# Second token chunk's residual rows and third chunk's attention outputs loaded into a finished key buffer

### What is the reference?

```python
mod = silu(condition) @ Wada + bada
sh_a, sc_a, gt_a, sh_m, sc_m, gt_m = jnp.split(mod, 6, axis=1)
xm = layernorm(x, g1, be1) * (1.0 + sc_a[:, None, :]) + sh_a[:, None, :]
x = x + gt_a[:, None, :] * causal_attention(xm, Wqkv, Wproj, bproj)
xm = layernorm(x, g2, be2) * (1.0 + sc_m[:, None, :]) + sh_m[:, None, :]
h = gelu(xm @ W1 + b1, approximate=False)
x = x + gt_m[:, None, :] * (h @ W2 + b2)
```

### Which lines change?

Three pieces of data move into the second key buffer, whose 512-column quarters are used up one after the other in the last group, as causal attention goes to ever earlier keys: the third chunk's outputs (`o_in`, and its high and low parts) and the second chunk's residual rows (`xs_c[1]`); the normalised rows `xn` of the later stage get the fourth quarter. The load of the residual rows is issued at the start of the last query chunk's preparation, after query chunk 1's steps, and the load of the third chunk's outputs after query chunk 2's steps; both were issued after the last step's scores. GpSimd adds the gated bias to the second chunk's residual rows at the last four steps of the last group, one 128-row tile at a step, where it did so after attention. ScalarE makes the third chunk's high part ahead of the first square root instead of after it. TensorE waits for the low parts of chunk 0 one by one. The maxima's small tiles and weight tiles of the MLP change their places.

```diff
@@ -113,26 +113,27 @@
             with ExitStack() as staged:
                 return [staged.enter_context(nc.sbuf_tensor(name, shape, dt)) for name, shape, dt in parts]
 
+        self.maxima_end = self.MROW * QC * 2 + self.MROW * 2 + 2 * P * 2
+        self.part = sb("part", [P, 2, self.MROW, QC])
+        self.mcol = sb("mcol", [P, 2, self.MROW])
+        self.m_hi = sb("m_hi", [self.MROW, 2, P], F32R)
+        self.m_lo = sb("m_lo", [self.MROW, 2, P], F32R)
         self.w_raw, self.ada, _, self.st_v, self.xs = over(
             ("w_raw", [P, KT, 3 * D], F32), ("ada", [P, KT, 2 * D], F32), ("rest_of_qx", [P, 4 * CH], F32),
             ("st_v", [P, TT, D], F32), ("xs", [P, 2, TT, D], F32))
         self.mod_raw, self.mod_acc = over(("mod_raw", [P, KT, KT, D], F32), ("mod_acc", [P, KT, BATCH, D], F32))
         at = over(*((f"{n}{b}", [P, KT, D], F32R) for b in range(BATCH) for n in ("p_hi", "p_lo")),
-                  *((n, [P, KT, CH], F32R) for n in ("o_lo0", "o_hi0", "under_x0", "o_lo1", "o_hi1", "o_lo2", "o_hi2")))
+                  *((n, [P, KT, CH], F32R) for n in ("o_lo0", "o_hi0", "under_x0", "o_lo1", "o_hi1")))
         self.p_hi, self.p_lo = at[0:4:2], at[1:4:2]
-        self.o_hi, self.o_lo = [at[5], at[8], at[10]], [at[4], at[7], at[9]]
+        self.o_hi, self.o_lo = [at[5], at[8]], [at[4], at[7]]
         at = over(*((n, [P, KT, D], F32) for n in ("under_p_hi0", "p_full0", "under_p_hi1", "p_full1", "o_in0", "under_o_hi0", "x0",
-                                                   "o_in1", "under_o_hi1", "o_in2", "under_o_hi2", "x1")))
-        self.p_full, self.o_in, self.xs_c = at[1:4:2], [at[4], at[7], at[9]], [at[6], at[11]]
+                                                   "o_in1")))
+        self.p_full, self.o_in, self.xs_c = at[1:4:2], [at[4], at[7]], [at[6]]
         _, self.p_raw = over(("under_p_raw", [P, 6, KT, D], F32), ("p_raw", [P, KT, D], F32))
         self.k_st = sb("k_st0", [P, GH, SEQ], F32R)
         self.qx_st = sb("qx_st", [P, 2, GH, CH], F32R)
         self.v_sb = sb("v_sb0", [P, KEYT, P])
         self.q_st = sb("q_st", [P, 2, GH, CH], F32R)
-        self.part = sb("part", [P, 2, self.MROW, QC])
-        self.mcol = sb("mcol", [P, 2, self.MROW])
-        self.m_hi = sb("m_hi", [self.MROW, 2, P], F32R)
-        self.m_lo = sb("m_lo", [self.MROW, 2, P], F32R)
         self.v_stored = ctx.enter_context(nc.semaphore("a_v_stored"))
 
 
@@ -926,7 +927,17 @@
         def sem(name):
             return K.sems.enter_context(nc.semaphore(name))
 
+        with ExitStack() as staged:
+            split = staged.enter_context(nc.sbuf_tensor("k_split1", [P, GH, SEQ], F32R))
+        with ExitStack() as staged:
+            whole = staged.enter_context(nc.sbuf_tensor("k_whole1", [P, GH, SEQ], F32))
         k_st = [E.k_st, sb("k_st1", [P, GH, SEQ], F32R)]
+        quarter = [slice(c * CH, (c + 1) * CH) for c in range(QC)]
+        E.o_hi.append(split[:, :, quarter[0]])
+        E.o_lo.append(split[:, :, quarter[1]])
+        E.o_in.append(whole[:, :, quarter[1]])
+        E.xs_c.append(whole[:, :, quarter[2]])
+        E.xn_c = whole[:, :, quarter[3]]
         qx_st, q_st = [E.qx_st[:, 0, :, :], E.qx_st[:, 1, :, :], sb("qx_st2", [P, GH, CH], F32R)], E.q_st
         v_sb = [E.v_sb, sb("v_sb1", [P, KEYT, P])]
         prob = sb("prob", [P, BUF, GH, CH])
@@ -1124,6 +1135,8 @@
                     load_x(0, K.x0_loaded)
                 steps_done(g, 1)
                 store_m_load_q(g, 3)
+                if not more:
+                    load_x(1, K.x1_loaded)
                 store_o(g, 1)
                 stored_o(g, 1)
                 if more:
@@ -1134,12 +1147,10 @@
                 else:
                     steps_done(g, 2)
                     load_o(1)
+                    load_o(2)
                 store_o(g, 2)
                 stored_o(g, 2)
                 if not more:
-                    steps_done(g, QC - 1)
-                    load_o(2)
-                    load_x(1, K.x1_loaded)
                     store_o(g, QC - 1)
 
             def load_o(n):
@@ -1198,9 +1209,17 @@
                         add(g, s - 1, more)
                     if not more and 0 <= s - FIRST_LOW < KT:
                         o_low(0, s - FIRST_LOW)
+                    if not more and s >= L.NS - TT:
+                        with_bias(s - L.NS + TT)
                 if not more:
                     for t in range(KT):
                         o_low(1, t)
+
+            def with_bias(s):
+                pool.wait_ge(K.x1_loaded, 16)
+                pool.wait_ge(gbias_ready, 1)
+                pool.wait_ge(K.xb_ready, TT)
+                nc.gpsimd.tensor_tensor(E.xs_c[1][:, s, :], K.gbias[:, 0, :], E.xs_c[1][:, s, :], ALU.add).then_inc(K.xb_ready, 1)
 
             def o_low(n, t):
                 pool.wait_ge(o_hi_ready, KT * n + t + 1)
@@ -1471,10 +1490,10 @@
                 if s == t == 0:
                     pe.wait_ge(p_hi_ready, 2)
                     pe.wait_ge(p_split, 1)
-                    pe.wait_ge(o_hi_ready, KT)
-                    pe.wait_ge(o_lo_ready, KT)
                 if t == 0:
                     pe.wait_ge(mx_free, item_count(g, i))
+                if s == 0:
+                    pe.wait_ge(o_lo_ready, t + 1)
                 for k, (a, c) in enumerate(terms(E.o_hi[0][:, t, cols], E.o_lo[0][:, t, cols], E.p_hi[0][:, t, :], E.p_lo[0][:, t, :])):
                     ins = nc.tensor.matmul(out[:, :], a, c, start=(t == 0 and k == 0), stop=(t == KT - 1 and k == 2))
                 if t == KT - 1:
@@ -1551,15 +1570,17 @@
         TILE = [P, KT, CH]
 
         o_hi, o_lo, o_in, xs = E.o_hi, E.o_lo, E.o_in, E.xs_c
-        _, xn, y = over(("kept", [P, 12, KT, D], F32), ("p_xn", [P, TT, D], F32), ("p_y", [P, 2, KT, CH], F32))
-        g_hi, g_lo, w1_hi3, w1_lo3, xr, w2_hi3, w1_hi2, *at = over(
-            ("m_g_hi", TILE, F32R), ("m_g_lo", TILE, F32R), ("w1_hi3", TILE, F32R), ("w1_lo3", TILE, F32R), ("m_xr", TILE, F32),
-            ("w2_hi3", TILE, F32R), ("w1_hi2", TILE, F32R), *((f"{n}1", TILE, F32R) for n in ("w1_lo", "w1_hi", "w2_lo", "w2_hi")),
-            *((f"{n}2", TILE, F32R) for n in ("w1_lo", "w2_hi", "w2_lo")), ("w2_lo3", TILE, F32R))
+        sb("under_maxima", [P, E.maxima_end])
+        xn = E.xn_c
+        _, y = over(("kept", [P, 13, KT, D], F32), ("p_y", [P, 2, KT, CH], F32))
+        g_hi, g_lo, w1_hi3, w1_lo3, w2_lo1, w2_hi1, w1_hi2, w1_lo1, w1_hi1 = over(
+            *((n, TILE, F32R) for n in ("m_g_hi", "m_g_lo", "w1_hi3", "w1_lo3", "w2_lo1", "w2_hi1", "w1_hi2", "w1_lo1", "w1_hi1")))
+        _, xr, w2_hi3, w1_lo2, w2_hi2, w2_lo2, w2_lo3 = over(
+            ("under_xr", [P, 9, KT, CH], F32), ("m_xr", TILE, F32), *((n, TILE, F32R) for n in ("w2_hi3", "w1_lo2", "w2_hi2", "w2_lo2", "w2_lo3")))
         sb("shared", [P, 15, KT, CH])
         first = [sb(f"{n}0", TILE, F32R) for n in ("w1_hi", "w1_lo", "w2_hi", "w2_lo")]
-        w1_hi, w1_lo = [first[0], at[1], w1_hi2, w1_hi3], [first[1], at[0], at[4], w1_lo3]
-        w2_hi, w2_lo = [first[2], at[3], at[5], w2_hi3], [first[3], at[2], at[6], at[7]]
+        w1_hi, w1_lo = [first[0], w1_hi1, w1_hi2, w1_hi3], [first[1], w1_lo1, w1_lo2, w1_lo3]
+        w2_hi, w2_lo = [first[2], w2_hi1, w2_hi2, w2_hi3], [first[3], w2_lo1, w2_lo2, w2_lo3]
         gbias = sb("m_gbias", [P, BATCH, D])
         xm_hi = sb("m_xm_hi", TILE, F32R)
         xm_lo = sb("m_xm_lo", TILE, F32R)
@@ -1716,8 +1737,6 @@
                 for t in range(TT):
                     nc.gpsimd.tensor_tensor(xs[n % 2][:, t, :], K.gbias[:, batch(n), :], xs[n % 2][:, t, :], ALU.add).then_inc(xb_ready, 1)
 
-            pool.wait_ge(xb_ready, TT)
-            with_bias(1)
             low(2)
             for n in range(NCH - 2):
                 if n + OB < NCH:
@@ -1764,8 +1783,8 @@
                 for t in range(KT):
                     nc.scalar.activation(xm_hi[:, t, :], src[:, t, :], ACT.Copy).then_inc(xm_hi_ready, 1)
 
+            high(2)
             std(0)
-            high(2)
             high(OB)
             for n in range(NCH - 2):
                 for t in range(KT):
```

### What does the profiler show before the change?

The page is one execution under the profiler, slowest core; times in us unless marked ns, Lnnn a source line. Parts: engine busy times, 40 slices in busy tenths (PEclk is TensorE's granted clock), DMA queues, the critical chain, the costliest instruction groups (busy, mean ns, idle before and its releaser), DMA issues.

```text
span 2195.6 us, 30718 instructions
## 1 busy us (share of the span) xinstructions
PE 2138.5 (97%) x11326; PEld 1442.9 (66%) x11326; DVE 1294.5 (59%) x2872; ACT 928.9 (42%) x1780; POOL 955.9 (44%) x380
## 2 busy tenths in 40 slices
PE   6999999999999999999999999899999999999999
PEld 5888885454545545444545544677888888888887
DVE  4777876777777777777777756785312222122122
ACT  2111114566566656656666566435322222222222
POOL 2001007979889797997979783660000000000000
PEclk9999999999999999999999999999999999999999
DMA  6538347136262433625244323694211011011010
GB/s 230 211 135 297 130 154 192 36 85 130 64 131 55 110 71 71 144 64 122 56 97 91 69 69 98 211 325 157 74 39 58 1 58 58 1 58 44 15 39 20
DMA packets 129309, 223.28 MB, mean 102 GB/s; under 512 B 8574, under 2 KB 26054, under 8 KB 128968
## 3 DMA queue, kind: packets, MB, share of 16 engines
q1 hardware_dynamic: 108568, 180.43, 30.5%
q10 hardware_dynamic: 20592, 40.90, 5.0%
HBM read 146.31 MB, written 74.98 MB: 101 GB/s over the span
## 4 chain that ended last, share of the span: by engine, by line
PE 86%; DVE 7%; issue 2%; POOL 2%; DMA 1%; ACT 1%; SPq 0%; DVEq 0%; POOLq 0%; ACTq 0%; PEldq 0%
PE p_acc L1956 16%; PE m_hid L1942 16%; PE acc L859 12%; PE st L1426 11%; PE mx L1406 11%; PE o_ps L1443 11%; PE r_ps L1450 3%; DVE part L1286 3%; POOL psum_k L1191 2%; PE p_acc L1921 2%; DVE unused L1282 2%; PE r_ps L1464 1%; PE acc L835 1%; PE misc L813 1%; PE tp L823 1%
## 5 line engine op out<-in xcount | busy, mean ns | idle before, releaser
L1225 ACT ACTIVATE prob<-st 128x512 f32<-128x512 f32 (+3 forms) x1280 | 607.5, 543 | 385.3 <-PE st L1426 360.4
L1191 POOL TENSOR_TENSOR psum_k<-psum_k,prob 128x2048 f32<-128x2048 f32 (+1 forms) x150 | 663.3, 4422 | 21.1 <-ACT prob L1225 6.0
L1286 DVE TENSOR_REDUCE part<-mx 128x1 f32<-128x512 f32 x707 | 455.3, 684 | 80.3 <-PE mx L1406 78.7
L1426 PE MATMUL st<-q_st,k_st 98*128 98x512 f32 (+3 forms) x1280 | 483.3, 390 | 3.2 <-PE r_ps L1450 1.4
L1406 PE MATMUL mx<-k_st,qx_st 96*128 96x512 f32 (+3 forms) x1196 | 466.0, 406 | 14.0 <-DVE part L1286 2.9
L1843 DVE TENSOR_TENSOR m_g_lo<-m_g,m_g_hi 128x512 fp32r<-128x512 f32 x128 | 88.6, 692 | 477.9 <-ACT m_g_hi L1760 477.7
L1426 PEld LDWEIGHTS st<-q_st,k_st 98*128 98x128 f32 x1280 | 241.5, 189 | 184.9 <-issue 102.4
L1406 PEld LDWEIGHTS mx<-k_st,qx_st 96*128 96x128 f32 x1196 | 223.6, 188 | 168.1 <-DVE part L1286 101.2
L1282 DVE CUSTOM_DVE_ANT_0 unused<-mx,mask_row 128x512 bf16<-128x512 f32 (+2 forms) x489 | 228.2, 486 | 128.7 <-PE mx L1406 124.9
L1753 ACT ACTIVATE m_g<-m_hid,vcol 128x512 f32<-128x512 f32 x128 | 88.2, 689 | 469.8 <-PE m_hid L1942 469.8
L1443 PE MATMUL o_ps<-prob,v_sb 128*32 128x512 f32 (+3 forms) x2560 | 275.7, 535 | 2.3 <-POOL prob L1174 2.3
(11 more groups left out here) (175 smaller groups left out, 2597.7 us busy)
## 6 DMA issues: line engine op xcount, KB each, us to landing
k_st<-qk_scratch SPq DMA_DIRECT2D x96, 256.0 KB, 8.1
qx_st<-qk_scratch SPq DMA_DIRECT2D x96, 256.0 KB, 5.0
q_st<-qk_scratch SPq DMA_DIRECT2D x96, 256.0 KB
qk_scratch<-st_hi ACTq DMA_DIRECT2D x16, 1024.0 KB, 4.2
qk_scratch<-st_lo ACTq DMA_DIRECT2D x16, 1024.0 KB, 6.8
xs<-in_x_dram SPq DMA_DIRECT2D x8, 1024.0 KB, 8.8
v_sb<-v_scratch SPq DMA_DIRECT2D x8, 1024.0 KB, 16.1
o_scratch<-o_sb SPq DMA_DIRECT2D x32, 256.0 KB, 2.3
```

What stands on the lines that cost most here:

```text
L1191: nc.gpsimd.tensor_tensor(dst, src, prob[:, s % BUF, :, m:], ALU.add).then_inc(pool_added, 1)
L1225: nc.scalar.activation(prob[:, s % BUF, h, m:], st[n % RING][:, m:], ACT.Exp, scale=SCALE).then_inc(exp_done, 1)
L1286: nc.vector.tensor_reduce(most, bank[:, 0:w], AX.X, ALU.max).then_inc(mx_free, 1)
L1426: nc.tensor.matmul(st[n % RING][:, m:], k_st[u][0:MROWS, h, kt * P:(kt + 1) * P], q_st[0:MROWS, pos % 2, h, m:], start=True, stop=True).th ...
```

### How fast was the old version?

| what | before |
| --- | --- |
| time, median of 3 | 2196.07 us |
| the profiled execution: time, span | 2197.59 us, 2195.6 us |
| TensorE matmul busy, share of the span | 2138.5 us, 97% |
| VectorE, ScalarE, GpSimd busy | 1294.5, 928.9, 955.9 us |
| TensorE busy from 1380 to 1400 us / from 1400 to 1420 us | 15.99 / 16.77 us |
| TensorE's wait at L1479 for the low parts of chunk 0 (GpSimd L1207) | 1.4 us, once |
| idle time of GpSimd ahead of its last four selections (L1174, from 1370.46 us on) | 5.38, 1.37, 3.00, 1.04 us |
| landing of the load of the second chunk's residual rows | issued at 1382.95 us, GpSimd's sums on them from 1391.10 us |
| attention's last product on TensorE, and the next matmul of the projection | ends at 1384.82 us, begins at 1385.01 us |
| last matmul of chunk 1's projection | begins at 1395.78 us |

### What was expected?

TensorE, busy 97% of the span, was taken to bound the kernel. The wait (5.85 us), clock's dip (about 2.5) and split wait (about 1) made 9 us; with the DMA term the sum was 8.3, or 2187.8 us, between 2184.5 and 2191.8.

### Faster or slower?

The kernel needs nearly the same time, 0.32% less.

The changed kernel took 2190.39 us, the median of 8 runs (2186.95 to 2191.99); the kernel before took 2197.59 us on the same chip (8 runs, 2192.52 to 2199.48). The ratio is 0.9968 with a 95% interval of 0.9957 to 0.9979, so 7.0 us less, between 4.6 and 9.4. The profiled execution of the changed kernel took 2191.45 us.

The account below looks back on a forecast made before the run.

Parts of the forecast that it names:

- The wait for the normalised rows goes, because GpSimd and VectorE no longer work side by side: After chunk 1's projection: TensorE's 5.85 us wait for chunk 0's normalised rows goes; rows ready at about 1395 us.
- GpSimd's sums fit between its last selections: GpSimd's bias sums, about 1.26 us each, fit its idle times before the last selections; last selection moves about 0.2 us.
- Waiting for chunk 0's low parts one by one saves about 1 us: TensorE's waiting for chunk 0's low parts one by one saves about 1 of 1.4 us.
- The clock's dip goes with the wait, 2.5 us: The clock's dip to 0.83 in the 20 us after TensorE's stop goes with the wait, worth about 2.5 us.
- The DMA gives back about 1 us: DMA-filled stretch from 1420 us, engines 0.99 busy: loads start earlier, 2 MB leave its front; DMA gives back only about 1 us.

### Why was the prediction right, and which of its steps failed?

The forecast was 2187.8 us, between 2184.5 and 2191.8, from a gain of 8.3 us; measured were 2190.39 us and 7.0 us (4.6 to 9.4). The main cause of the measured gain, by the times, is that GpSimd's work for the next two chunks no longer lies on VectorE's first normalisation, so that the first normalised rows are ready 9.2 us earlier (43.3 instead of 52.5 us after GpSimd's first low part of chunk 0) and TensorE's wait of 5.85 us for them is gone. With both loads, GpSimd's sums and ScalarE's high part put back, so that of the change only TensorE's waits for chunk 0's low parts one by one and the new places of the tiles were left, the wait was 5.5 us and the kernel took 2194.76 us, 0.9993 of the kernel before (0.9983 to 1.0003), against 0.9968 (0.9957 to 0.9979) for the whole change: 4.4 us between the two medians. The traces give this part less. From GpSimd's first low part to the program's end it is 846.2 us before, 843.8 us with the one-by-one waits alone and 841.8 us changed: 2.4 us for these waits and 2.0 us for all the rest. So the removed wait and what removes it are shown; that it is worth the larger part of the 7.0 us is shown by the times alone.

- **The wait for the normalised rows goes, because GpSimd and VectorE no longer work side by side.** Right. The forecast put the rows about 10 us after the start of the second chunk's projection; they came after 9.35 us (1390.89 against 1381.54). Four normalising operations took 1.91 us. With ScalarE's high part alone put back behind the first square root, GpSimd's low parts ran from 1388.66 us, the same operations took 3.78 us, and a wait of 2.27 us returned. The Trainium skill, "SBUF — State Buffer", section "SBUF: two separate sides", says that VectorE and GpSimd share one pair of ports, locked for a whole instruction, and that a VectorE instruction with one SBUF input outside the two-port modes stays clear of it. The trace agrees: statistics took 2.47 us beside GpSimd (1384.50 us) and residual sums from PSUM 2.47 us beside it (1413.46 us), the times that they have without it.
- **GpSimd's sums fit between its last selections.** Right, but not needed. From the first to the last of the four selections it is 7.43 us instead of 7.31. With the sums put back behind attention, the loads still early, the kernel took 2190.88 us, as good as 2190.39. What counts is the early load, which lets GpSimd start without its wait of 7.7 us, and ScalarE's order: the two pairs of kernels that differ in this order alone have ratios of 0.9968 and 0.9982, and of 0.9971 and 0.9986, 3 us each, though each pair's intervals overlap. Early loads without either new order gave 1.5 us, with intervals that overlap as well.
- **Waiting for chunk 0's low parts one by one saves about 1 us.** Mis-sized: the next selection comes 1.6 us earlier after the first low part (11.78 us instead of 13.41). In the medians it was worth 1.5 us where it was the only part left (interval from 3.7 faster to 0.7 slower) and 2.0 where it was the only part undone. In the traces it was worth 2.4 us to the program's end where it was the only part left, and nothing where it was the only part undone (841.7 us against 841.8).
- **The clock's dip goes with the wait, 2.5 us.** This step failed. The wait for the first rows went, but two new waits of 2.80 and 2.23 us came behind it, 5.0 us of the 5.85. The granted clock from 1400 to 1420 us fell to 0.74 from 0.83, and TensorE was busy for 14.97 us of these 20 where it had been busy for 16.77. From 1375 to 1480 us the mean granted clock is 0.95 in both kernels.
- **The DMA gives back about 1 us.** This step failed too, and it is the larger one. It looked at how full the DMA engines are and not at the queue. The next load waits for the store of chunk 0's rows as well as for the normalised rows. The store is issued behind the store of attention's last outputs, 38.4 us after GpSimd's first low part (40.1 before, and 38.4 with the one-by-one waits alone), and nothing that brings the normalised rows forward moves it. It took 11.3 us (12.4 before), so with the rows 9.2 us earlier the load came 2.7 us earlier, of which 1.6 us are the one-by-one waits', and the residual sums of the third chunk 3.7 us earlier. Before, the store had landed and the rows were ready in the same moment, 52.5 us; the change took one of two chains of equal length away. With the broadcasts of the MLP's second bias and VectorE's product on them moved out of this place, the load came another 3.7 us earlier, the MLP began 5.0 us earlier and the kernel took 2187.83 us; how much of that is the broadcasts and how much the product (1.23 us, with 1.11 us of wait ahead of the second chunk's residual sums) stays open. The volume itself is no cost: with two extra copies of 1 MB, most of them ahead of the store, the kernel took 2191.72 us and the MLP began no later. The Trainium skill, "DMA: Bandwidth & Descriptors", section "Anatomy of one DMA — SWDGE (gpsimd) path", gives about 2 us and 436 GB/s for a single DMA issued from GpSimd, an estimate of 4.4 us for 1 MB. The store here, issued from SyncE, took 11.3 us with other loads around it, and 8.6 us without the two broadcasts.

The two failed steps make the traced gain smaller than the forecast: 4.4 us from the same point to the end of the program. The two profiled spans differ by 6.2 us, and 1.8 of them arose ahead of the change, where the instructions are the same. The 4.4 us lie just below the lower end of the measured interval, 4.6 us; where the rest of the median's 7.0 comes from, if it is not the spread of the runs, stays open. So the mechanism of the first step was right, but that the time came as near as 2.6 us to the forecast is in part luck: the traces show about half of the forecast gain. Open as well is why single parts undone cost 0.5 to 2.3 us in the medians while the traces show the MLP begin 0.2 to 1.8 us earlier there than in the changed kernel.

### What carries over to other kernels?

When a wait ends on an engine that is slowed by its neighbour, look at what the neighbour waited for: here a late load put 10 us of GpSimd's work onto VectorE's critical operations, and loading earlier was what made room. Before a long wait is priced in full, look for a second chain that ends at the same moment; here the store landed in the same moment as the rows were ready, and of 9.2 us on the rows 2.7 were left at the next load. A queue in which a load waits for a store is a chain of its own, whatever share of the DMA engines is busy.

### What did the runs show of the hardware?

- While two loads of 256 KB that spread one row of 2 KB over 128 partitions were under way together with a load and a store of 1 MB each, the DMA engines were busy for 0.97 of the time and moved 105 GB/s (1387 to 1390 us); six microseconds later they moved 375 GB/s at the same share. With the two loads elsewhere it was 188 GB/s at a share of 0.64 in the same stretch, and the store of 1 MB was followed by the next load after 8.6 us instead of 11.4.
- Two extra copies of 1 MB (342 GB/s at a share of 0.96 from 1382 to 1388 us) lengthened the same store's way to landing by only 1.1 us (12.4 us instead of 11.3), and nothing of it is left at the stage's end.
- The same instructions ahead of the change took 1347.6 to 1350.5 us in the ten traces, a spread of 2.9 us in one core's program, almost half of the gain in question.
